# Level 1 feed-forward: expert products in three fp32r passes on split operands

## What was changed

Each fp32 operand of the experts' products is split in an upper part (rounded to fp32r) and a lower part (the operand less the upper part, as fp32r), and each fp32 matmul becomes three fp32r ones: upper x upper, lower x upper, upper x lower. ACT makes the upper parts: of the weights (stage (3, "w"), once per pair of experts for up, once per expert for down), of the gathered rows (the copy that `turn` made anyway) and of the activations (three copies per expert, each of two blocks). The lower parts are made on DVE (`lower_x`, `lower_h`, `lower`), except the weights of expert 0, which POOL does ahead of its gathers. The upper weights lie in the space of `xT` and `xn`; the lower ones over the raw weights.

```diff
--- before.py
+++ after.py
@@ -2675,25 +2675,53 @@
         T = lambda name, shape, dt=F32: K.tile(name, shape, dt, sc)
         sc.enter_context(clip.early)
         wg, br, iota, tno = T("wg", [128, 2, 32]), T("br", [128, 8]), T("iota", [128, 256]), T("tno", [128, 16])
-        w1 = [T(f"up{k}", [128, 2, F]) for k in range(2)]
-        w2, w2r = [T(f"down{k}", [128, 5, 256]) for k in range(3)], [T(f"downr{k}", [43, 256]) for k in range(3)]
+        w1, w1l = zip(*[K.shared(f"up{k}", [128, 2, F], sc) for k in range(2)])
+        w2, w2l = zip(*[K.shared(f"down{k}", [128, 5, 256], sc) for k in range(3)])
+        w2r, w2rl = zip(*[K.shared(f"downr{k}", [43, 256], sc) for k in range(3)])
+        flatT, flatN = K.xT_parts[:].rearrange("p c t -> p (c t)"), K.xn_parts[:].rearrange("p i d -> p (i d)")
+        w1h = [flatT[:, k * 2 * F:(k + 1) * 2 * F].rearrange("p (c m) -> p c m", c=2) for k in range(2)]
+        XTl = [flatT[:, 4 * F + 512 * k:4 * F + 512 * k + 512].rearrange("p (c t) -> p c t", c=2) for k in range(2)]
+        w2h = [flatN[:, 1280 * k:1280 * k + 1280].rearrange("p (c m) -> p c m", c=5) for k in range(3)]
+        w2rh = [flatN[0:43, 3840:4096], flatT[0:43, 4 * F + 1024:4 * F + 1280], T("downrh", [43, 256], F32R)[:]]
         norm, mark = Norm(K), {}
         router = Router(K, sc, norm, wg, (br[:], lambda: mark["w"]))
         info, inf2, gf = T("info", [128, 8, 16, 3], F32R), T("inf2", [128, 8, 16, 2, 3], F32R), T("gf", [128, 8, 16])
         sa, sb, rk, lo, half = T("sa", [128, 8, 16]), T("sb", [128, 8, 16]), T("rk", [128, 8, 16]), T("lo", [128, 8, 16]), T("half", [128, 2, 8, 16])
         oh = [T(f"oh{k}", [128, 16, 128], F32R) for k in range(2)]
         gid, idi = T("gid", [128, 16, 3]), T("idi", [128, 16], I32)
-        X, XT = [T(f"x{k}", [128, 256]) for k in range(4)], [T(f"xT{k}", [128, 2, 256]) for k in range(2)]
-        hT, yf = [T(f"hT{k}", [128, 6, 256]) for k in range(2)], [T(f"yf{k}", [128, 256]) for k in range(4)]
+        X, XT = [T(f"x{k}", [128, 256]) for k in range(4)], [T(f"xT{k}", [128, 2, 256], F32R) for k in range(2)]
+        hT, hTl = zip(*[K.shared(f"hT{k}", [128, 6, 256], sc) for k in range(2)])
+        hTh, yf = [T(f"hTh{k}", [128, 6, 256], F32R) for k in range(2)], [T(f"yf{k}", [128, 256]) for k in range(4)]
         wt, xs_in, sum_in, added, back_in = L("weights"), L("xs_in"), L("sum_in"), K.gathered("scattered"), [L(f"x_back{g}") for g in range(4)]
         w1_in, w2_in, x_in = [L(f"up_in{k}") for k in range(2)], [L(f"down_in{k}") for k in range(3)], [K.gathered(f"gathered{k}") for k in range(4)]
         info_ok, pre, rank, oh_ok, id_ps, gid_ok, idi_ok = (S("info"), S("gate_before"), S("rank"), S("onehot"), S("id_ps"),
                                                             S("ids"), S("idi"))
         turned, xt_ok, h_ps, h_ok, y_ps, yf_ok, step = (S("x_turned"), S("xT"), S("h_ps"), S("h"), S("y_ps"), S("y_gated"),
                                                         S("dve_step"))
+        w1_hi, w1_lo, w2_hi, w2_lo = S("up_hi"), S("up_lo"), S("down_hi"), S("down_lo")
+        w1_lo0, w2_lo0, xl_ok, h_hi, h_lo = S("up_lo_first"), S("down_lo_first"), S("xT_lo"), S("h_hi"), S("h_lo")
         rows = lambda m: 128 if m < 5 else 42
         order = [5, 4, 3, 2, 1, 0]
         ones_ok = S("ones")
+
+        def split_w(e, w, n, upper):
+
+            q, k = n // 2, n % 3
+            if n % 2 == 0:
+                if upper:
+                    w.wait_ge(w1_in[q % 2].at(q // 2 + 1))
+                    e.activation(w1h[q % 2], w1[q % 2][:], ACT.Copy).then_inc(*w1_hi.up())
+                else:
+                    w.wait_ge(w1_hi.at(q + 1))
+                    e.tensor_tensor(w1l[q % 2][:], w1[q % 2][:], w1h[q % 2], ALU.subtract).then_inc(*(w1_lo if q else w1_lo0).up())
+            if upper:
+                w.wait_ge(w2_in[k].at(3 * (n // 3 + 1)))
+                e.activation(w2h[k], w2[k][:], ACT.Copy)
+                e.activation(w2rh[k], w2r[k][:], ACT.Copy).then_inc(*w2_hi.up())
+            else:
+                w.wait_ge(w2_hi.at(n + 1))
+                e.tensor_tensor(w2l[k][:], w2[k][:], w2h[k], ALU.subtract)
+                e.tensor_tensor(w2rl[k][:], w2r[k][:], w2rh[k], ALU.subtract).then_inc(*(w2_lo if n else w2_lo0).up())
 
         def sp(e):
             w = K.w(e)
@@ -2753,7 +2781,7 @@
 
             def turn(n):
                 if n >= 1:
-                    w.wait_ge(xt_ok.at(n))
+                    w.wait_ge(xl_ok.at(n))
                 for u in range(2):
                     s = 2 * n + u
                     w.wait_ge(x_in[s % 4].at(s // 4 + 1))
@@ -2764,26 +2792,29 @@
 
             def up(n):
                 q = n // 2
-                w.wait_ge(w1_in[q % 2].at(q // 2 + 1))
-                w.wait_ge(xt_ok.at(n + 1))
+                w.wait_ge(w1_lo.at(q) if q else w1_lo0.at(1))
+                w.wait_ge(xl_ok.at(n + 1))
                 for m in range(6):
-                    j = 6 * n + m
+                    j, o = 6 * n + m, slice(m * 128, m * 128 + rows(m))
                     if j >= 3:
                         w.wait_ge(h_ok.at(j - 2))
-                    matmuls(e, bank[1 + j % 3][0:rows(m), 0:256],
-                            [(w1[q % 2][:, c, m * 128:m * 128 + rows(m)], XT[n % 2][:, c, :])
-                             for c in range(2)]).then_inc(*h_ps.up())
+                    three(e, bank[1 + j % 3][0:rows(m), 0:256],
+                          [([a[q % 2][:, c, o] for a in (w1h, w1l)], [a[n % 2][:, c, :] for a in (XT, XTl)])
+                           for c in range(2)]).then_inc(*h_ps.up())
 
             def down(n):
-                z, h, a, r = bank[5 + n % 2], hT[n % 2], w2[n % 3], w2r[n % 3]
-                w.wait_ge(h_ok.at(6 * n + 6))
-                w.wait_ge(w2_in[n % 3].at(3 * (n // 3 + 1)))
+                z, h, a, r = bank[5 + n % 2], (hTh[n % 2], hTl[n % 2]), (w2h[n % 3], w2l[n % 3]), (w2rh[n % 3], w2rl[n % 3])
+                w.wait_ge(w2_lo.at(n) if n else w2_lo0.at(1))
                 if n >= 2:
                     w.wait_ge(yf_ok.at(2 * n - 2))
                 for u in range(2):
-                    o = z[:, u * 256:(u + 1) * 256]
-                    t = matmuls(e, o, [(h[0:128 if k < 5 else 43, k, u * 128:(u + 1) * 128], a[:, k, :] if k < 5 else r[:])
-                                       for k in range(6)])
+                    s = slice(u * 128, (u + 1) * 128)
+                    for k in range(6):
+                        w.wait_ge(h_lo.at(3 * n + k // 2 + 1))
+                        M, c = (128, 128) if k < 5 else (43, 42)
+                        up_, lo_ = (a[0][:, k, :], a[1][:, k, :]) if k < 5 else (r[0], r[1][:])
+                        t = matmuls(e, z[:, u * 256:(u + 1) * 256], [(h[0][0:M, k, s], up_), (h[0][0:M, k, s], lo_), (h[1][0:c, k, s], up_[0:c])],
+                                    start=k == 0, stop=k == 5, skip=True)
                 t.then_inc(*y_ps.up())
 
             ticks(8, {1: ids, 3: turn, 4: up, 5: down}, order)
@@ -2796,6 +2827,7 @@
             clip.pool(e)
             for k in range(2):
                 e.memset(hT[k][:, 5, :], 1.0).then_inc(*ones_ok.up())
+            split_w(e, w, 0, False)
 
             def fetch(n):
                 w.wait_ge(xs_in.at(4))
@@ -2848,6 +2880,26 @@
             for u in range(2):
                 t = e.tensor_tensor(inf2[:, :, :, u, :], info[:], half[:, u].unsqueeze(3).to_broadcast([128, 8, 16, 3]), ALU.mult)
             t.then_inc(*info_ok.up())
+
+            def lower(n):
+                if n:
+                    split_w(e, w, n, False)
+
+            def lower_x(n):
+                w.wait_ge(xt_ok.at(n + 1))
+                e.tensor_tensor(XTl[n % 2].rearrange("p c t -> p (c t)"), bank[4][:], XT[n % 2][:].rearrange("p c t -> p (c t)"),
+                                ALU.subtract).then_inc(*xl_ok.up())
+
+            def lower_h(n):
+                for m in range(0, 6, 2):
+                    w.wait_ge(h_hi.at(3 * n + m // 2 + 1))
+                    if m < 4:
+                        e.tensor_tensor(hTl[n % 2][:, m:m + 2, :], hT[n % 2][:, m:m + 2, :], hTh[n % 2][:, m:m + 2, :],
+                                        ALU.subtract).then_inc(*h_lo.up())
+                    else:
+                        e.tensor_tensor(hTl[n % 2][:, 4, :], hT[n % 2][:, 4, :], hTh[n % 2][:, 4, :], ALU.subtract)
+                        e.tensor_tensor(hTl[n % 2][0:42, 5, :], hT[n % 2][0:42, 5, :], hTh[n % 2][0:42, 5, :],
+                                        ALU.subtract).then_inc(*h_lo.up())
 
             def places(n):
                 if n >= 2:
@@ -2873,7 +2925,7 @@
                     e.tensor_scalar(yf[s % 4][:], bank[5 + n % 2][:, u * 256:(u + 1) * 256], gid[:, s, 1:2], None,
                                     ALU.mult).then_inc(*yf_ok.up())
 
-            ticks(8, {0: places, 2: ids, 5: down}, order)
```

(14 more changed lines are left out.)

## What the kernel has to compute

```python
F = 682
logits = xf @ Wr + br
Sm = softmax(logits)
G_t, idx_t = top_k(Sm.T, 256)          # each expert takes 256 of 2048 tokens
tokens = xf[idx]                       # 256 x 8 x 256
mid = silu(einsum('keh,ehf->kef', tokens, Wu) + bu)    # Wu = W_up[expert // 2]
out = einsum('kef,efh->keh', mid, W_down) + b_down
y = zeros_like(xf).at[idx].add(G[..., None] * out)
```

## The kernel as it stood

| | us |
|---|---|
| median of 3 runs (3496.88 to 3499.03) | 3497.11 |
| span of the profiled execution | 3494.6 |
| first `up` record to the end of the last `down` | 1140.76 to 1248.07, 107.3 |
| PE busy of 56.00 in 1138 to 1194; of 54.00 in 1194 to 1248 | 56.00; 53.44 |
| granted PE clock there (share of full speed) | 0.93; 1.00 |
| granted PE clock in 1094 to 1138 | 0.73 |
| ACT: copy of 128x512 from PSUM (`turn`) | 0.597 |
| ACT: Silu of 128x256; table load ahead of the first | 0.474; 1.283 |
| DVE: tensor-tensor subtract 128x512, PSUM minus SBUF (another layer) | 0.691 |
| DVE: tensor-tensor 128x384, all in SBUF (router) | 0.56 |
| DVE: gate multiply 128x256 from PSUM | 0.480 |
| POOL: tensor-tensor subtract 128x512 to fp32r (another layer) | 1.281 |

### Profiler output for the unedited kernel

How to read it: one execution, slowest core, us unless ns; L and a number is a source line. 1 busy time by engine, 2 the same in 40 slices (tenths; PEclk the granted TensorE clock), 3 DMA queues, 4 the chain that set the end, 5 groups by cost and what they waited for, 6 DMA issues and landing times.

```text
span 3494.6 us, 92056 instructions
## 1 busy us (share of the span) xinstructions
PE 3185.2 (91%) x38710; PEld 2641.3 (76%) x38710; DVE 2200.2 (63%) x5273; ACT 1310.4 (37%) x3233; POOL 1158.8 (33%) x1787
## 2 busy tenths in 40 slices
PE   7988658988997979999999889979999999998997
PEld 5866548546985758888888767768888878887886
DVE  5757743356677147666676578864444458887567
ACT  5643201233222224444444543332222336665221
POOL 6767224122004433333333353300000035554024
PEclk9999869999998989999999999989999999998999
DMA  5620258451004332111111100023112222212000
GB/s 165 198 82 4 86 196 273 135 181 50 3 3 140 94 76 64 51 51 51 50 50 51 59 2 2 3 69 97 61 61 73 67 60 53 54 53 69 3 9 21
DMA packets 212324, 250.64 MB, mean 72 GB/s; under 512 B 17964, under 2 KB 192105, under 8 KB 208841
## 3 DMA queue, kind: packets, MB, share of 16 engines
q1 hardware_dynamic: 204424, 234.52, 21.5%
q0 software_dynamic: 7488, 10.23, 1.6%
HBM read 224.13 MB, written 20.45 MB: 70 GB/s over the span
## 4 chain that ended last, share of the span: by engine, by line
PE 73%; DVE 11%; issue 7%; POOL 4%; ACT 3%; DMA 1%; SPq 0%; DVEq 0%; POOLq 0%; ACTq 0%
PE psum L203 44%; PE psum L3803 11%; PE psum L1013 2%; PE psum L997 2%; PE psum L4077 2%; PE psum L3346 1%; PE psum L3320 1%; POOL l2a_ss L1666 1%; PE psum L4067 1%; PE psum L3243 1%; ACT g_xn L3680 1%; DVE l2x_sm L3576 1%; POOL l0a_ms L1227 1%; PE psum L636 1%; PE psum L658 1%
## 5 line engine op out<-in xcount | busy, mean ns | idle before, releaser
L267 POOL TENSOR_SCALAR g_rs<-g_mv 128x4 f32<-128x4 f32 x24 | 4.9, 203 | 778.3 <-DVE g_mv L410 777.8
L3803 PE MATMUL psum<-l2f_hhi,l2f_whi 128*128 128x512 f32 x512 | 199.2, 389 | 0.0
L3803 PE MATMUL psum<-l2f_hlo,l2f_whi 128*128 128x512 f32 x512 | 199.2, 389 | 0.0
L3803 PE MATMUL psum<-l2f_hhi,l2f_wlo 128*128 128x512 f32 x512 | 199.2, 389 | 0.0
L203 PE MATMUL psum<-l2x_kT,l2x_Qp 128*128 128x257 f32 x768 | 177.5, 380 | 1.7 <-ACT g_xn L3680 1.6
L3857 DVE CAST l2f_hhi<-l2f_tmp 128x512 fp32r<-128x512 f32 x96 | 41.0, 427 | 202.0 <-ACT l2f_tmp L3922 200.9
L203 PEld LDWEIGHTS psum<-l2x_kT,l2x_Qp 128*128 128x128 f32 x768 | 140.8, 190 | 19.9 <-issue 2.0
L3922 ACT ACTIVATE l2f_tmp<-psum,g_cols 128x512 f32<-128x512 f32 x64 | 44.2, 690 | 240.1 <-PE psum L3803 240.1
L3680 ACT ACTIVATE g_xn<-psum,l2x_sm 128x257 f32<-128x257 f32 x192 | 89.0, 473 | 90.4 <-DVE l2x_sm L3583 90.4
L4288 ACT ACTIVATE l3x_P<-psum,l3x_sm 128x257 f32<-128x257 f32 x256 | 117.9, 480 | 2.6 <-DVE l3x_sm L4195 2.5
L214 ACT ACTIVATE l2x_Pc<-psum 128x384 f32<-128x384 f32 x128 | 61.3, 494 | 150.4 <-PE psum L203 150.4
(11 more groups left out here) (911 smaller groups left out, 10576.7 us busy)
## 6 DMA issues: line engine op xcount, KB each, us to landing
l2f_raw<-L2f_h SPq DMA_DIRECT2D x64, 512.0 KB, 3.5
l0f_w<-L0f_w SPq DMA_DIRECT2D x23, 1024.0 KB
l0x_ctxT<-ctxT SPq DMA_DIRECT2D x64, 257.0 KB, 2.8
l1x_ctxT<-ctxT SPq DMA_DIRECT2D x64, 257.0 KB, 5.9
l0x_ctok<-ctx SPq DMA_DIRECT2D x64, 256.0 KB, 3.3
l1x_ctok<-ctx SPq DMA_DIRECT2D x64, 256.0 KB
l2x_cT<-ctxT SPq DMA_DIRECT2D x64, 256.0 KB, 2.8
l2x_tok<-ctx SPq DMA_DIRECT2D x128, 128.0 KB, 2.9
```

What stands on the lines that cost most here:

```text
L3803: t = e.matmul(z, a, b, start=c == 0 and u == 0, stop=c == 7 and u == 2)
```

## Expected

It expected a chain through ACT and DVE to replace PE as the bound: the expert stage at about 105 us against 107.3, the head 3.4 us later, in sum +1 us, giving 3498 us, range 3486 to 3513.

## Timing with the edit

Change in run time: +0.27%.

| | us |
|---|---|
| before, median of 16 runs (3491.87 to 3502.08) | 3498.16 |
| after, median of 16 runs (3494.50 to 3520.66) | 3505.10 |
| ratio after / before, 95% interval | 1.0027 (1.0014 to 1.0039) |
| span of the profiled execution, before / after | 3494.6 / 3504.3 |
| first up to the end of the last down, before / after | 107.3 / 115.7 |

The change makes the kernel slower by 0.27%. This ratio is not the quotient of the two medians, which is 1.0020; the means are 9.7 us apart, 1.0028. The time also scatters more: 26 us from the lowest run to the highest, against 10 before. The mean granted clock of the whole run goes with it: 0.945 to 0.949 in the seven runs of 3509.9 us and more, 0.949 to 0.954 in the other nine. In the two profiled executions the last down ends 11.1 us later (1259.2 against 1248.1): 2.8 us are the head, 8.4 us the expert rounds.

The account below looks back on a forecast made before the run.

Parts of the forecast that it names:

- 23 us in all: PE's expert products: 24 per expert at 0.36 us instead of 0.48 save 2.9 us a round, if PE stays the bound.
- the round is 12.7: Expert round set by ACT and DVE: gains 0.9 us where there were ids, loses 0.6 where there were none.
- 2 to 4 in each: PE's waits in each expert round, 2 to 4 us, feared to bring the granted clock down.
- two of these rounds are 14.2 us: Ahead of up(2) and up(4): a one-hot of 2.28 us and the up weights' subtraction make rounds about 14.2 us.
- the stage takes about 105 us: Expert rounds with Silu table load and slow clock at the start: about 105 us against 107.3 before.
- the likeliest case: Whole kernel at 3498 us; a time within 0.2% of before was given chance 0.48.
- the way to a slower end: Waits lower the granted clock, stretching up and down passes: about 3512 us; slower by over 0.2% had chance 0.30.
- the 3.4 in the sum: Stage head: POOL splits expert 0's weights first and gathers at about 1133, not 1129.5, 3.4 us later.

## Looking back

### Why the prediction was right or wrong

The main cause: the experts' matmuls did get cheaper, but PE's work was replaced as the bound by a chain through ACT and DVE, and in most of the rounds with waits on that chain PE lost its clock. The stage from the first up to the end of the last down took 107.3 us before and 115.7 after. Two more kernels part this. With DVE making the activations' lower parts ahead of the next expert's rows, and nothing else changed, it took 90.9 us: so the passes alone are worth 16.4 us of gain. With the order of the change, but PE's waits filled with products that nobody reads, it took 104.0 us: the order on DVE costs 13.1. Without the filling it took 115.7: the low clock costs 11.7 more. These are one execution of each kernel, and they hold a first round in which the clock was low in all four, by differing amounts (16.3 us before, 15.0 after, 14.2 and 17.1 in the other two). From the second up on the three terms are 14.3, 10.2 and 13.8. The head of the stage costs another 2.8 us. The clock decides between a loss and no measurable difference. With the waits filled the whole kernel took 0.9987 (0.9970 to 1.0003) of the time before; without, 1.0027 (1.0014 to 1.0039); with the other order 0.9939 (0.9918 to 0.9959).

- Said: three fp32r passes step by 0.12 us each, 0.36 against 0.48 for the two fp32 records, 23 us in all were PE to stay the bound. The step was right (0.12 us in the kernel after), the sum too large: 16.4 us came with PE as the bound. Most of the rest went to the last chunk of down, of 42 rows and one of ones: around each change in the number of rows the step is 0.21 to 0.22 us, four times in each 128-token half, so that down takes 5.0 us in place of the 4.3 of 36 steps, 5 to 6 us over 8 experts.
- Said: the round is then set by six Silus and three copies on ACT, the copy of the next rows, their subtraction on DVE and then the lower parts of the activations; ACT's copies end at 6.1 us of a round, PE may start down at 8.3, and the round is 12.7. This chain is what the trace shows. Counted from the start of up(3), the up products of expert 3, at 1185.26, ACT's copies ended at 5.7 and down started at 7.7. With the waits filled and the clock at 1.00 the six rounds between the first and the last took 12.6 to 12.9 us. That down starts 0.6 us earlier and itself takes 5.0 in place of 4.4 (the longer steps just named) nearly cancels. PE was to be done with its other work at 5 to 6.5 us of a round; it was done at 5.0 where there were no one-hot products and at 7.2 where there were, so that its waits were 2.7 us in two rounds and at most 1.0 in the others, not 2 to 4 in each.
- Said: two of these rounds are 14.2 us, since a one-hot and the up weights' subtraction stand ahead of up(2) and up(4). This step failed. The weights of up(4) were ready 12.8 us after the start of up(3) (1198.06), about when down ends at the full clock; with the waits filled up(4) started 12.9 us after up(3), and up(2) 12.9 us after up(1). Rounds of 14.2 us do stand in the kernel after, but another cause made them: down(1) and down(3) took 6.4 and 6.5 us in place of 5.0, in part at 0.21 us a step, and the next up began right behind each. That the figure agrees is luck.
- Said: the stage takes about 105 us, "with the Silu table load and a slow clock at the start". With the clock kept up it took 104.0, in part because errors cancel: the six middle rounds took 76.6 us where four of 12.7 and two of 14.2 make 79.2, the last took 10.2 in place of 9.5, and the first, for which the prediction has no figure, 17.1. But the step that made the forecast too low is the clock: the likeliest case counted a slow one only at the start. The fall of the clock by waits stood in the text as the way to a slower end, about 3512 us, and it happened. The profiled execution of after lost 11.7 us to it; the execution with the first weights' split moved to DVE had a stage of 126.4 us, 22.4 more than with the waits filled. Seven of the 16 runs of after took 3509.9 us or more. The median run, 3505.1 us, lies 7 above the forecast of 3498.
- What could have told: the trace of before showed a granted clock of 0.73 from 1094 to 1138, where PE was busy 34 of 44 us, beside 1.00 from 1194 to 1248, where it was busy 53.44 of 54. A forecast in which PE turns from never waiting to waiting 0.5 to 3 us in each round needed a price for each round at the lower clock: 4.5 us (17.2 less 12.7). The Trainium skill, page "TensorE: Matmul & The Clock Gate", section "What's actually happening", says that the gate opens or closes by how busy PE has been lately. By that rule the trace agrees: 1.00 in every round but the first with PE's waits filled, 0.71 and 0.70 in the two with waits of 2.68 us.
- Said: POOL's split of the weights of expert 0 delays the first gather by 3.4 us, to about 1133. It came later, at 1135.69 in place of 1129.54: POOL's last subtraction, of 43x256, took 2.76 us beside DVE's one-hot. Of these 6.15 us 2.8 reached the first up, since the second gather then ran faster (0.97 us in place of 2.94). That 2.8 is near the 3.4 in the sum is luck again. With the split on DVE the time from the first one-hot to the first up was 17.1 us, against 22.4 with it on POOL.

### What to carry to other kernels

Where a change takes work from a bound PE and gives work to two other engines, write down the order of each engine's work in a round and follow what PE waits for: here one swap in the order of DVE was worth 10 to 13 us in itself and brought back the 12 to 14 of the clock, and turned a loss of 0.27% into a gain of 0.61%. Do what the next product needs first, and what the next round needs after it. And price PE's waits twice, once for their own length and once for the products behind them at 0.21 us a step in place of 0.12. When several executions of a kernel scatter more than before, look at the granted clock of the stage.

### What the runs showed of the hardware

- Waits far shorter than a round were followed by a lower clock, though not each time. In the kernel after, PE had waited 1.00 us ahead of down(2) and the window around it has a clock of 1.00; ahead of down(4) it waited 1.00 us as well, and the window has 0.88. With waits of 2.68 us ahead of down(5) and down(6) it was 0.71 and 0.70. Which windows fall differs from run to run: with the split of the first weights moved to DVE and the same chain, the third, fourth and fifth rounds (16.2, 17.1 and 17.2 us) had a clock of 0.70, with waits of 1.00 us ahead of down and none longer. What decides between them is open.
- A change in the number of rows costs PE about 0.1 us, and the step behind it as much again. In the profile's PE timeline of the kernel after (down(2), clock 1.00) the steps are 0.21 us in place of 0.12 where 128 rows go to 43 and where 42 go back to 128, and 0.22 again behind the first product of the new kind; from 43 to 42 rows it stays 0.12. Why is not shown.

```profile
1181.96 0.28 PE L203 MATMUL psum<-g_xn_parts,l1f_hT_parts 128*128 128x256 f32 x1
1182.17 0.38 PE L203 MATMUL psum<-l1f_downrh,l1f_hTh 43*128 43x256 f32 x1
1182.39 0.27 PE L203 MATMUL psum<-l1f_downr_parts,l1f_hTh 43*128 43x256 f32 x1
1182.51 0.28 PE L203 MATMUL psum<-l1f_downrh,l1f_hT_parts 42*128 42x256 f32 x1
1182.72 0.39 PE L203 MATMUL psum<-g_xn_parts,l1f_hTh 128*128 128x256 f32 x1
1182.94 0.28 PE L203 MATMUL psum<-l1f_down_parts,l1f_hTh 128*128 128x256 f32 x1
```

- DVE and POOL stretched each other. The one-hot of 128x2048 took 2.28 us in the kernel before and with the split on DVE, and 4.99 beside POOL's subtraction of 128x1280; POOL's subtraction of 43x256, issued while that one-hot ran, took 2.76, nearly as long as the 128x1280 one (2.90). The Trainium skill, page "SBUF — State Buffer", section "SBUF: two separate sides", says that a DVE operation with two SBUF inputs and a GpSimd one that reads SBUF take turns on a shared port, whole instruction by whole instruction. By that rule the trace agrees, with 4.99 us for 2.28 and 2.76 us for a tile a fifth as wide.
